# The last norm, the router and the shared expert as one phase, with wider weight transfers and paired second weights

### What is the reference?

```python
    x = x + jnp.tanh(g_xattn[0]) * _L0_xattn_ref(_layernorm(x, axis=-1), ctx_1024, ...)
    x = x + jnp.tanh(g_ffn[0]) * _L0_ffn_ref(_layernorm(x, axis=-1), ...)
    x = x + jnp.tanh(g_xattn[1]) * _L1_xattn_ref(_layernorm(x, axis=-1), ctx_1024, mask_Bx1xSxS2_ff1, ...)
    x = x + jnp.tanh(g_ffn[1]) * _L1_ffn_ref(_layernorm(x, axis=-1), ...)

    def _L1_ffn_ref(hidden_states, norm_weight, router_w, sw1, sb1, sw2, sb2, ew1, eb1, ew2, eb2):
        var = jnp.mean(jnp.square(hidden_states), axis=-1, keepdims=True)
        normed = hidden_states * jax.lax.rsqrt(var + 1e-08) * norm_weight
        shared = jnp.maximum(normed @ sw1 + sb1, 0.0) @ sw2 + sb2      # 256 -> 1024 -> 256
        flat = normed.reshape(-1, d)
        probs = jax.nn.sigmoid(flat @ router_w.T)
        scores, idx = jax.lax.top_k(probs, TOPK)                       # 2 of 8 experts
        w = scores / (jnp.sum(scores, axis=-1, keepdims=True) + 1e-06)
        comb = jnp.zeros((T, E), dtype=flat.dtype).at[jnp.arange(T)[:, None], idx].add(w)
        h = jnp.maximum(jnp.einsum('td,edh->teh', flat, ew1) + eb1[None, :, :], 0.0)
        eo = jnp.einsum('teh,eho->teo', h, ew2) + eb2[None, :, :]
        return shared + jnp.einsum('teo,te->to', eo, comb).reshape(b, s, -1)
```

### What was edited?

The last norm, the router and the shared expert become one block, `moe_front_phase`. The layer norm and the RMS norm become one scale and one shift per row, applied once and in place, half of the rows on VectorE and half on ScalarE; the norm's weight is folded into the scale of the weights when they are split. The shared expert's steps start as soon as the first rows are transposed; the router's VectorE operations are laid between them, and its TensorE work stands between steps. Group boundaries are unrolled. Weights arrive in 36 transfers of 512 KB (before 72 of 256 KB) into three buffers. The rows before the norm are stored to the output during the attention, read back by groups, added to and stored again; the slots are zeroed during the attention too. In the routed phase the high and low halves of the second weights lie side by side, so that one matmul of 512 columns does what two of 256 did; VectorE then adds the two halves of the result. The steps of the routed phase issue all six products of the first weights together.

```diff
-CH, LB = 512, 4
+CH, LB = 1024, 3
 # attention1_phase, SP
+            sp.wait_ge(zeros_made, 1)
+            sp.dma_start(xg.rearrange("(p r) d -> p r d", p=128),
+                         zeros[:].unsqueeze(1).to_broadcast([128, MAXT, ROW])).then_inc(cleared, 16)
+            def keep(b):
+                sp.wait_ge(job_lo, NUMBER["W", b] + 1)
+                sp.dma_start(out[b], x_res[:, b, :]).then_inc(kept, 16)
...
+def moe_front_phase(nc, A, x_full, xh, xl, ident32, tanh_g, w1, w2, tile_expert, tile_hot, tile_b1, xg, out, kept,
+                    cleared):
+        RANK_AT, MOVE_AT, COUNTED = 5, 8, 14
+        CHUNKS = {4: [4], 6: [5], 8: [6], STEPS: [29], STEPS + 1: [30], STEPS + 2: [31], STEPS + 3: [32, 33]}
+        CHUNKS.update({n: [n - 3] for n in range(10, STEPS)})
...
+            for c in range(NW):                                        # SP
+                wait(sp, w_lo, c - LB + 1)
+                e, q = source(c)
+                sp.dma_start(stage[:, c % LB, :], A["w"][e][:, q * CH:(q + 1) * CH]).then_inc(arrived[c % LB], 16)
...
+            def route():                                               # PE
+                pe.wait_ge(rw_ready, 1)
+                pe.wait_ge(x_lo, NG * KD)
+                for t in range(B):
+                    tt, c = slice(t * S, (t + 1) * S), t * 2 * E
+                    wide = [rw[:, k].rearrange("p a e -> p (a e)") for k in range(KD)]
+                    nc.tensor.matmul(px[0:S, 0, c:c + 2 * E], xh[:, 0, tt], wide[0], start=True, stop=False)
+                    for k in range(KD):
+                        nc.tensor.matmul(px[0:S, 0, c:c + E], xl[:, k, tt], rw[:, k, 0, :], start=False, stop=False)
+                    mm = nc.tensor.matmul(px[0:S, 0, c:c + 2 * E], xh[:, 1, tt], wide[1], start=False, stop=True)
+                mm.then_inc(logits, 1)
...
+            for g in range(NG):
+                transpose(g)
+                if g < NG - 1:
+                    up(g)
+            route()
+            for n in range(LAG, STEPS + LAG):
+                if n < STEPS:
+                    up(n)
+                second(n - LAG)
+                if n == RANK_AT:
+                    rank()
+                if n == MOVE_AT:
+                    move_weights()
...
+            for t in range(HALF, B):                                   # ACT
+                nc.scalar.activation(norm[:, t, 0:D], norm[:, t, 0:D], ACT.Identity, bias=small[:, 7, t:t + 1],
+                                     scale=small[:, 6, t:t + 1]).then_inc(normed_act, 1)
+                if t % 4 == 3:
+                    high_x(t // 4 - 2)
...
+            for t in range(HALF):                                      # DVE
+                nc.vector.tensor_scalar(norm[:, t, 0:D], norm[:, t, 0:D], mv[:, t, 0:1], small[:, 6, t:t + 1],
+                                        ALU.subtract, ALU.mult).then_inc(normed, 1)
+            split(0)
+            low_x(0)
+            split(1)
+            low_x(1)
...
+            low(4)
+            split(4)
+            link(nc.vector.tensor_tensor(share[:], top[:, :, 0:2].rearrange("p t i -> p i t"),
+                                         rden[:].unsqueeze(1).to_broadcast([S, 2, B]), ALU.mult))
...
+            for n in range(10, STEPS + LAG + 1):
+                if n < STEPS:
+                    low(n)
+                for c in CHUNKS.get(n, ()):
+                    split(c)
+                if n % HC1 == LAG and n > LAG:
+                    add(n // HC1 - 1)
...
 # routed_experts_phase, PE
             for i in range(MAXT + LAG):
                 for j in range(HC1):
-                    for n in range(3):
-                        if i >= LAG:
-                            down(i - LAG, j, n)
-                        if n < KD and i < MAXT:
-                            up(i, j, n)
+                    if i >= LAG:
+                        down(i - LAG, j)
+                    if i < MAXT:
+                        up(i, j)
+                    if i >= LAG:
+                        down_low(i - LAG, j)
...
+                pair[i, j] = w2f[:, bass.ds(at2[i] + j * 2 * D, 2 * D)]
+                nc.tensor.matmul(p2[:, i % 2, :], hh[:, i % HR, j * 128:(j + 1) * 128], pair[i, j], start=(j == 0),
+                                 stop=False)
+            def down_low(i, j):
+                mm = nc.tensor.matmul(p2[:, i % 2, 0:D], hl[:, i % HR, j * 128:(j + 1) * 128], pair[i, j][:, 0:D],
+                                      start=False, stop=(j == HC1 - 1))
```

More of the change, by code:

```diff
@@ L1039, in _ @@
             sp.dma_start(bo[:], A["L1_xattn_wo_b"].partition_broadcast(S)).then_inc(small_in, 16)
+            sp.wait_ge(zeros_made, 1)
[4 more added lines that the diff above has]
+                sp.dma_start(out[b], x_res[:, b, :]).then_inc(kept, 16)
             for b in range(1, B):
                 load(b)
+                if b >= 3:
+                    keep(b - 3)
+            for b in range(B - 3, B):
+                keep(b)
         @block.tensor
@@ L1318, in router_phase @@
-def router_phase(nc, A, xh, xl, rw, norm, slot_idx, tile_expert, tile_hot, wT, b2, xg, stage, arrived,
-                 ident32, tanh_g):
+def moe_front_phase(nc, A, x_full, xh, xl, ident32, tanh_g, w1, w2, tile_expert, tile_hot, tile_b1, xg, out, kept,
+                    cleared):
+    LAG, RING = 3, 4
+    NW = 4 * (E + 1)
+    SHARED = E - 1
     with ExitStack() as ctx:
         sb, ps, sem = make_allocators(nc, ctx)
[L1331 to L1361, removed]
-        block = ctx.enter_context(nc.Block())
@@ new lines, in moe_front_phase @@
+        norm = x_full
+        stage = sb("m_stage", [128, LB, CH])
+        stats, mv = sb("m_stats", [S, B, 6]), sb("m_mv", [S, B, 2])
+        small = sb("m_small", [S, 8, B])
+        nw, nws = sb("m_nw", [128, KD]), sb("m_nws", [128, KD])
+        rw32, rw = sb("m_rw32", [128, KD, E]), sb("m_rw", [128, KD, 2, E], F16)
+        b2_32, b2 = sb("m_b2_32", [E + 1, D]), sb("m_b2", [E + 1, 2, D], F16)
+        wT = sb("m_wT", [E + 1, 2, B, S], F16)
+        lg, prob = sb("m_lg", [S, B, E]), sb("m_prob", [S, B, E])
@@ new lines, in moe_front_phase @@
+        (consts, small_in, stat_chain, var_ready, std_ready, scale_ready, normed, normed_act, nw_ready, rw_hi,
+         rw_ready, x_transposed, x_hi, x_lo, logits, summed, exp_done, chain, both_ready, ranked, wts_ready,
+         wt_moved, wt_hi, wt_lo, b2_hi, b2_ready, slots_ready, numbered, scattered, w_hi, w_lo, up_done, relu_done,
+         h_hi, h_lo, down_done, bias_chain, added, gate_made, stored) = (sem(f"m_{n}") for n in names)
+        arrived = [sem(f"m_w_in{i}") for i in range(LB)]
@@ L1364, in _, with staged, scale_of @@
+        def staged(c):
+            e, q = source(c)
+            st = stage[:, c % LB, :]
+            return st if q < KD else st.rearrange("p (j n) -> p j n", n=D)
+        def scale_of(c):
+            e, q = source(c)
+            return nws[:, q:q + 1] if q < KD else WS
         @block.sync
         def _(sp):
[L1366 to L1369, removed]
@@ L1393, in _ @@
+            pool.wait_ge(wts_ready, 1)
+            for t in range(B):
+                for i in range(2):
+                    nc.gpsimd.indirect_dma_start(xg, bass.IndirectOffsetOnAxis(slot_idx[:, i, t:t + 1], 0),
+                                                 norm[:, t, :], None).then_inc(scattered, 16)
+            pool.wait_ge(scattered, 2 * B * 16)
         @block.tensor
         def _(pe):
[L1395 to L1410, removed]
@@ L1411, in _, with transpose @@
-            mm.then_inc(transposed, 1)
+            def transpose(g):
+                if g < 2:
+                    pe.wait_ge(normed, TG * (g + 1))
+                else:
+                    pe.wait_ge(normed_act, TG * (g - 1))
+                for k in range(KD):
+                    j = g * KD + k
+                    wait(pe, x_lo, j - 3)
+                    for i in range(TG):
+                        mm = nc.tensor.transpose(p2[:, j % 4, i * S:(i + 1) * S],
+                                                 norm[:, g * TG + i, k * 128:(k + 1) * 128], ident32[0:S, 0:S])
+                    mm.then_inc(x_transposed, 1)
@@ new lines, in rank, with move_weights @@
+            def rank():
+                pe.wait_ge(consts, 6)
+                pe.wait_ge(both_ready, 1)
+                for i, m in enumerate((before, ones)):
+                    mm = nc.tensor.matmul(px[:, 1, i * B * E:(i + 1) * B * E], m[:],
+                                          both[:].rearrange("p t e -> p (t e)"), start=True, stop=True)
+                mm.then_inc(ranked, 1)
+            def move_weights():
+                pe.wait_ge(wts_ready, 1)
+                pe.wait_ge(chain, COUNTED)
+                for g in range(NG):
+                    wait(pe, wt_lo, g - 1)
+                    for i in range(TG):
+                        mm = nc.tensor.transpose(px[0:E, g % 2, i * S:(i + 1) * S], wts[:, g * TG + i, :],
```

(140 more changed lines are left out.)

482 lines of the change are left out of this document (216 added, 266 removed).

### Where does the old version spend its time?

How to read it: one execution, slowest core, us unless ns; L and a number is a source line. 1 busy time by engine, 2 the same in 40 slices (tenths; PEclk the granted TensorE clock), 3 DMA queues, 4 the chain that set the end, 5 groups by cost and what they waited for, 6 DMA issues and landing times. The chain is left out here.

```text
span 1823.0 us, 42354 instructions
## 1 busy us (share of the span) xinstructions
PE 1451.5 (80%) x15716; PEld 1041.0 (57%) x15716; DVE 1250.1 (69%) x3221; ACT 1137.1 (62%) x2446; POOL 227.0 (12%) x193
## 2 busy tenths in 40 slices
PE   1899999999999936800658898988984479699997
PEld 1566666667666623400636666666662357578786
DVE  6567767776777776486548889888887686344443
ACT  5466666666666633477328888888883267355554
POOL 4400001000100012020040000000000170022222
PEclk9999999999999977955859999999996589799999
DMA  5100001000010010000010000000000585322221
GB/s 143 42 28 18 19 18 36 19 18 19 22 33 10 2 52 1 0 0 0 24 36 14 26 26 15 26 26 15 26 6 4 129 259 170 102 38 40 41 41 22
DMA packets 51871, 71.27 MB, mean 39 GB/s; under 512 B 5769, under 2 KB 40930, under 8 KB 51682
## 3 DMA queue, kind: packets, MB, share of 16 engines
q1 hardware_dynamic: 45106, 61.18, 11.9%
q0 software_dynamic: 6576, 7.48, 2.4%
HBM read 48.44 MB, written 21.11 MB: 38 GB/s over the span
## 5 line engine op out<-in xcount | busy, mean ns | idle before, releaser
L520 ACT ACTIVATE a_pt<-a_ps_t 125x336 f16<-125x336 f32 x256 | 102.7, 448 | 107.5 <-PE a_ps_t L451 107.2
L1173 ACT ACTIVATE a_p<-a_s,a_nb 112x375 f32<-112x375 f32 x256 | 140.9, 598 | 28.4 <-DVE a_nb L1274 28.1
L292 PE MATMUL a_ps_o<-a_vh,a_pt 125*128 125x64 f16 (+1 forms) x1536 | 152.8, 183 | 3.4 <-ACT a_pt L1186 0.8
L294 PE MATMUL a_ps_o<-a_vh,a_pt 125*128 125x64 f16 (+1 forms) x1536 | 151.2, 182 | 0.0
L293 PE MATMUL a_ps_o<-a_vl,a_pt 125*128 125x64 f16 (+1 forms) x1536 | 151.0, 182 | 0.0
L1098 PE MATMUL a_ps_t<-ident,a_p 112*128 112x112 f32 x768 | 117.5, 283 | 41.6 <-ACT a_p L1173 40.8
L1792 ACT ACTIVATE e_h<-e_p,tile_b 128x128 f32<-128x128 f32 x280 | 86.9, 367 | 101.3 <-PE e_p L1747 101.3
L512 ACT ACTIVATE a_p<-a_ps_s,a_nb 112x375 f32<-112x375 f32 x256 | 144.1, 573 | 2.8 <-DVE a_scaled L592 2.8
L292 PEld LDWEIGHTS a_ps_o<-a_vh,a_pt 125*128 125x128 f16 x1536 | 133.3, 98 | 17.2 <-ACT a_pt L1186 8.7
L293 PEld LDWEIGHTS a_ps_o<-a_vl,a_pt 125*128 125x128 f16 x1536 | 130.8, 98 | 11.0 <-issue 0.2
L1098 PEld LDWEIGHTS a_ps_t<-ident,a_p 112*128 112x128 f32 x768 | 79.3, 145 | 96.3 <-issue 80.8
(11 more groups left out here) (335 smaller groups left out, 4762.7 us busy)
## 6 DMA issues: line engine op xcount, KB each, us to landing
w_stage<-in_w SPq DMA_DIRECT2D x72, 256.0 KB, 3.4
a_ctx<-in_ctxT SPq DMA_DIRECT2D x16, 375.0 KB, 3.7
ctx<-a_cx SPq DMA_DIRECT2D x16, 375.0 KB, 4.5
a_cx<-ctx SPq DMA_DIRECT2D x16, 375.0 KB, 3.3
slots_in<-r_zeros SPq DMA_DIRECT2D x1, 4637.5 KB, 24.3
e_xt<-slots_in SPq DMA_DIRECT2D x35, 132.5 KB, 2.1
a_mask<-in_mask SPq DMA_DIRECT2D x16, 164.1 KB, 2.4
x_res<-in_x SPq DMA_DIRECT2D x1, 1792.0 KB, 10.2
```

The lines of the kernel that those rows point to most:

```text
L292: nc.tensor.matmul(out, wh, mh, start=(i == 0), stop=False)
L294: last = nc.tensor.matmul(out, wl, mh, start=False, stop=(i == n - 1))
L520: nc.scalar.activation(pt[:, g % 2, i, 0, :, 0:S], ps_t[0:KV, i, 0:NKV * S].rearrange("p (t s) -> p t s", t=NKV), ACT.Copy).then_inc(pt_hi, 1)
L1173: nc.scalar.activation(p32[:, g % 2, i, 0:NC], s2[:, g % 2, i, :], ACT.Exp, bias=nb[:, g % 2, i:i + 1], scale=-1.0).then_inc(exp_done, 1)
```

### How fast was the old version?

| | us |
|---|---|
| median of 3 executions | 1828.58 (1825.91 to 1829.58) |
| the profiled execution: its time, and its span | 1824.87, 1823.0 |
| PE busy, whole span | 1451.5 (80%) |
| DVE busy, whole span | 1250.1 (69%) |
| ACT busy, whole span | 1137.1 (62%) |
| mean granted clock of TensorE | 0.902 |
| start of the last norm's first instruction | 1393.42 |
| first matmul of the shared expert | 1459.97 |
| first matmul with expert weights of the routed phase | 1583.00 |

### Did it help?

Faster: a run takes 1.9% less time than it did.

The changed kernel takes 1794.44 us, median of 8 executions (1791.33 to 1797.35), beside 1829.08 us of the kernel before on the same chip. The ratio is 0.9807 (95% interval 0.979 to 0.9824): 1.9% faster, inside the predicted range. The profiled executions are 29.7 us apart.

| stretch | before, us | after, us | difference |
|---|---|---|---|
| start to the second attention's first context load | 921.9 | 921.6 | -0.4 |
| that load to the last norm's statistics | 471.5 | 481.8 | +10.3 |
| norm's statistics to the first routed matmul with expert weights | 189.6 | 181.8 | -7.8 |
| that matmul to the end | 240.0 | 208.2 | -31.8 |
| span | 1823.0 | 1793.3 | -29.7 |

What follows compares the result with a forecast made beforehand. Limits in turn: VectorE's norm, router and first splits; TensorE with boundary waits in the shared expert; TensorE in the routed tiles. 1828 - 32 (merged phase) - 8 (routed) = 1788 us, shaded to 1786, range 1763 to 1806.

Steps and rivals of the forecast that it cites:

- The pairing: Routed stage: columns stay the same, 8 of 74 matmuls per tile go; 0.2 us each, 8 us for 35 tiles.
- TensorE is busy 99.15 of 100 us: Routed tiles: TensorE taken as the limit there, at 6.5 us a tile.
- Norm and router off the path: Norm to first shared matmul: that matmul about 18 us after the norm's start instead of 66.5; 48 us gained.
- Given back in the shared steps: Shared expert: router work, logits and boundary waits give back much of the 48 us gained, leaving some 32 us.
- the router's work between the early steps: Early shared steps: VectorE's router work and weight splits make some seven steps about 4 us instead of 2.8.
- its logits: Early shared steps: the router's logits stand in TensorE's queue ahead of the fourth step, about 6 us.
- their 5 us each again: Shared expert's group boundaries: the wait for the addition, now after a weight split, stays at 5 us each.
- The last splits after the final step cost what they do now: End of the shared expert: the last weight splits after the final step cost the same as before.
- Zeroing and storing during the attention should be hidden: Attention: zeroing the slots and storing rows there should add no time.
- TensorE at half clock through the shared expert: Shared expert: VectorE's crowding keeps TensorE's clock at 0.50, 79 us of matmuls become 144, kernel about 1845; slower given 0.03.

### Why was the prediction right in its number and wrong in its reasons?

The forecast was 1786 us, 1763 to 1806; 1794.44 was measured, beside 1829.08 before. In the traces the second attention became 10.3 us longer, the merged phase (from the norm's statistics to the first routed matmul) 7.8 us shorter, and the routed stretch (from there to the end) 31.8 us shorter. The main cause of the gain is the pairing of the second weights, to which the forecast gave 8 us of 40. With only the pair taken apart, the kernel took 1830.24 us, ratio 0.9994 (0.9978 to 1.001): everything else in the change together, as it stands, gives nothing.

- **The pairing, forecast 8 us.** The routed stretch shrank by 31.8 us, and taking the pair apart brought back 34. The failed step is "TensorE is busy 99.15 of 100 us" in the routed stage, read as a bound by the matmuls themselves, so that 8 of 74 gone would give 0.2 us a tile. (That is 7 us for 35 tiles, which the sum has as 8.) Matmuls overlap in the record, so their busy share stays near full while their starts drift apart: 99.28 us of 100 with 1141 matmuls, 100.00 with 1344. The count shows it: 1138 matmuls in 100 us before are 15.4 tiles of 6.5 us, and the same 74 matmuls take 5.5 us when their addresses are fixed. The missing microsecond per tile was TensorE's own instruction issue. In each of a tile's eight steps stand 9 matmuls and 6 instructions that only compute addresses from the expert's number. Without those 6 (every tile then uses the weights of one expert), but still unpaired, a tile took 5.5 us and the kernel 1796.77. The pair takes out one matmul and one address instruction per step, and that suffices: the tile stands at 5.50 us. The other difference in that phase, six products issued in a row, is worth nothing that can be seen: the routed stretch was 208.6 us with it undone, beside 208.2, and the kernel took 1798.48 us (ratio 0.9817, interval 0.9786 to 0.9847).
- **Norm and router off the path, forecast 48 us.** Right: the first shared matmul comes 19.1 us after the norm's statistics begin, before 66.5.
- **Given back in the shared steps, forecast 16 us.** Mis-sized: from the first shared matmul to the first routed one it took 162.7 us instead of 123.0, so 39.7 were given back. The forecast named the router's work between the early steps (seven steps 1.2 us longer each) and its logits (6 us), which come to 14. The first group of 448 rows, up to the second group's first relu, took 13.3 us more than before, which fits; what cost how much in there was not tested, and a clock of 0.61 over 13 us may have a part in it. The other 26 us stand where the forecast put nothing, and two of its sentences failed.
  - The waits for the addition at the three group boundaries were to stay, "their 5 us each again". TensorE's wait for it went from 9.2 us over the three to 22.4, and ScalarE's for the next group's first product from 15.1 to 23.2. VectorE now adds behind a 1.28 us weight split. With the later read-back described next, TensorE's sum was 17.1 us; with the addition ahead of the split as well, 10.4, and the merged phase fell by 7.9 us.
  - "The last splits after the final step cost what they do now": the queue that brings the weights also stores and reads back rows, and waits 5 to 6 us for each store to land before it issues the next weights. ScalarE then waited 4.87 and 4.48 us for weights ahead of the last two boundaries and 5.95 us after the final step. From the last step's relu to the first routed matmul it took 30.8 us, before 21.5. With the read-back two transfers later the merged phase fell by 9.0 us in the trace, though the kernel's median fell by 3.9 alone.

  With both edits, and the zeroing moved as below, the merged phase takes 164.9 us: 24.7 less than the 189.6 before, where 32 were forecast.
- **"Zeroing and storing during the attention should be hidden", forecast 0.** The attention became 10 us longer. The 4.6 MB zeroing stood in the queue between the first batch's loads and the second's, and the second context arrived after 26 us instead of 3.3. Behind the last loads it costs nothing: from the first context load to the last mask load 409.0 us, before 408.2 and in the changed kernel 417.8, and the kernel took 1786.94 us, ratio 0.9756, interval 0.9726 to 0.9785. The sixteen row stores, which stayed, cost under 1 us.
- **TensorE at half clock through the shared expert, forecast as the way to 1845 us.** It did not come: over the three groups from the first shared matmul to the last group's first relu the mean clock was 0.83, before 0.88. It was 1.00 and 0.98 in the long stretches between boundaries, 0.54 to 0.62 in the 7 to 9 us around them, and 0.61 over 13 us of the first group, where the router's work was. (The sum behind 1845 does not come out as written: 144 us of matmuls for 79 are 65 more, and 1786 and 65 make 1851.)

That the number was near is luck, as the errors cancelled: 24 us too little for the pairing, 24 too much for the merged phase, and 10 unseen in the attention. With the three losses mended (the zeroing behind the last loads, the read-back later, the addition first) the same change takes 1770.0 us, ratio 0.969 (0.9665 to 0.9715).

### What carries over to other kernels?

Where operands of a matmul stream are picked by registers, count all of TensorE's instructions in a step and compare the distance from unit to unit with the columns over the clock; a busy share of 99% says nothing about that. Fewer, wider matmuls can then pay through the instructions they save and not through the array. A large transfer, a wait for a store, or a weight split ahead of the addition that frees an accumulator delays all that stands behind it in the same queue or engine: place each where nothing behind it is needed soon.

### What was not expected of the hardware?

- Six address instructions beside nine matmuls per step, eight steps a tile, held TensorE at 6.5 us a tile; five beside eight did not hold it (5.50 us, the columns' pace), though with little to spare. One matmul and one address instruction less per step moved the kernel by 1.9%.
- 74 weight loads in 5.5 us, busy 95.08 of 100 us, were hidden wholly behind 74 matmuls.
- Queued behind a 26.0 us transfer, a 375 KB load took 12.81 us to issue and arrived 26 us later. "DMA: Bandwidth & Descriptors" of the Trainium skill, section "Queues, rings and completion order", says that each DMA engine consumes the descriptors of one queue in ring order. The trace agrees: the context issued 0.65 us behind the zeroing was waited for until 955.43 us, and the zeroing landed at 954.6.
- At the attention's end, with the same instructions, the granted clock was 0.77 over 23 us in one profiled execution and 0.50 over 20 us in another, and from the last batch's mask load to the norm they took 64.0 and 72.1 us.
